# Four graph layers in one pipeline: the output's store moves to the head of the transfer queue's turn

## The diff under test

The block that stores OUT moves from the fifth place of the queue's turn to the first, ahead of the load of LNADJ2. Its waits and its transfer are the same, and so is everything on the other engines.

```diff
             def turn(t):
+                if t.has(6):
+                    t.apart()
+                    t.wait_ge(out_sb, t.now(6))
+                    t.wait_ge(out_stored, t.was(6), 16)
+                    v = t.i - (6)
+                    dst = out_dram[:, v] if t.fixed else out_dram[:, bass.ds(v, 1)].rearrange("t u g d -> t (u g) d")
+                    sp.dma_start(dst, OUT[:]).then_inc(out_stored, 16)
                 if t.has(2):
                     t.apart()
                     t.wait_ge(adj2_in, t.was(2), 16)
...
                     sp.dma_start(X0[:], x_src).then_inc(x_in, 16)
-                if t.has(6):
-                    t.apart()
-                    t.wait_ge(out_sb, t.now(6))
-                    t.wait_ge(out_stored, t.was(6), 16)
-                    v = t.i - (6)
-                    dst = out_dram[:, v] if t.fixed else out_dram[:, bass.ds(v, 1)].rearrange("t u g d -> t (u g) d")
-                    sp.dma_start(dst, OUT[:]).then_inc(out_stored, 16)
                 if t.has(4):
                     t.apart()
                     t.wait_ge(adj3_in, t.was(4), 16)
```

## The computation

```python
# layer 0: 8 heads
logits = einsum('bhqd,bhkd->bhqk', q, k) / sqrt(DK) + log(clip(adj, 1e-8))[:, None]
x = layer_norm(x + (softmax(logits) @ v) @ Wo.T + bo)
# layer 1: one head
scores = where(adj == 0, -1e18, einsum('bod,bid->boi', x @ Wq + bq, x @ Wk + bk) / sqrt(DFF))
x = layer_norm(x + (where(adj == 0, 0, softmax(scores)) @ x) @ Wc)
# layer 2: 8 heads
scores = einsum('bihd,bjhd->bhij', Q, K) / sqrt(hd) + (a[:, :, None] + c[:, None, :] + b_g + log(adj + 1e-9))[:, None]
x = softmax(scores) @ V + x
# layer 3: one head of rank one
f = x @ fc_w.T + fc_b
masked = f @ q_w.T + q_b + (f @ k_w.T + k_b).T + (1 - adj) * -1e9
out = softmax(leaky_relu(masked, 0.01)) @ f + x
```

## Baseline

| What | Before |
| --- | --- |
| median of 3 runs | 2153.69 us (2148.51 to 2156.01) |
| profiled execution, its own time and span | 2153.95 us, span 2152.2 us |
| TensorE busy (matmul), granted clock | 88%, 0.989 of full speed |
| VectorE, ScalarE, GpSimd busy | 80%, 78%, 47% |
| store of OUT, issue to landing | 64 of 256 KB, median 3.2 us |
| transfer queue's wait for VectorE's NM of layer 1, L985 (ahead of the load of BIAS1) | 356.3 us in 63 waits |

### Its profile

One profiled execution on the slowest core, in us unless ns is written; L12 is line 12 of the kernel. 1 busy time (PEld: TensorE's weight loads), 2 busy tenths in 40 slices (PEclk: granted clock), 3 DMA queues, 4 the chain that ended last, 5 costly groups with the idle time before them and its releaser, 6 DMA issues. The chain is left out here.

```text
span 2152.2 us, 66287 instructions
## 1 busy us (share of the span) xinstructions
PE 1892.5 (88%) x20264; PEld 1693.4 (79%) x20264; DVE 1732.0 (80%) x7890; ACT 1668.3 (78%) x5970; POOL 1013.7 (47%) x775
## 2 busy tenths in 40 slices
PE   5889899898898899898898899898898898898886
PEld 4778788788788788788788788788788788788775
DVE  3687887887888888888888888888888888888884
ACT  3777887887887887877877877877887877877873
POOL 1454554544544544544544544544544544544541
PEclk9999999999999999999999999999999999999997
DMA  3111111111111111111111111111111111111100
GB/s 108 33 38 32 46 35 41 46 34 42 46 32 44 46 32 42 48 32 41 49 32 41 49 32 41 49 32 41 49 32 41 49 32 41 49 32 41 44 23 25
DMA packets 115717, 88.33 MB, mean 41 GB/s; under 512 B 7520, under 2 KB 105824, under 8 KB 115680
## 3 DMA queue, kind: packets, MB, share of 16 engines
q1 hardware_dynamic: 114528, 85.49, 13.6%
q10 hardware_dynamic: 1152, 2.38, 0.3%
HBM read 71.06 MB, written 16.78 MB: 41 GB/s over the span
## 5 line engine op out<-in xcount | busy, mean ns | idle before, releaser
L649 ACT ACTIVATE E<-E,NM 128x128 f32<-128x128 f32 x2048 | 791.5, 389 | 64.0 <-DVE NM L818 64.0
L1104 POOL TENSOR_TENSOR E<-E,RS 128x1024 f32<-128x1024 f32 x256 | 513.5, 2006 | 309.0 <-DVE RS L990 170.3
L818 DVE CUSTOM_DVE_ANT_0 E<-score_ps,BIAS 128x128 f32<-128x128 f32 x2048 | 456.1, 282 | 44.4 <-PE score_ps L372 44.4
L649 ACT ACTIVATION_READ_ACCUMULATOR E<-E,NM 128x1 f32 x2048 | 386.2, 189 | 0.0
L1130 POOL TENSOR_TENSOR X<-Z,rows 128x512 f32<-128x512 f32 x64 | 81.6, 1274 | 643.4 <-ACT Z L760 643.4
L380 PE MATMUL score_ps<-ident,E 128*128 128x128 f32 x2048 | 273.4, 277 | 26.6 <-POOL E L1104 26.5
L380 PEld LDWEIGHTS score_ps<-ident,E 128*128 128x128 f32 x2048 | 234.4, 143 | 51.0 <-POOL E L1104 43.5
L372 PE MATMUL score_ps<-KT,QT 32*128 32x128 f32 x4096 | 150.2, 282 | 47.7 <-DVE NM L818 44.7
L372 PEld LDWEIGHTS score_ps<-KT,QT 32*128 32x128 f32 x4096 | 127.8, 186 | 70.1 <-issue 56.3
L818 DVE DVE_READ_ACCUMULATOR2_ANT NM<- 128x1 f32 x2048 | 166.1, 81 | 0.0
L314 PE MATMUL work<-XT_hi,s_wk_hi 128*128 128x256 f32 x512 | 149.8, 293 | 14.2 <-DVE XT L829 14.2
(11 more groups left out here) (178 smaller groups left out, 5921.5 us busy)
## 6 DMA issues: line engine op xcount, KB each, us to landing
X0T<-in_xt SPq DMA_DIRECT2D x64, 256.0 KB, 2.6
X<-in_x SPq DMA_DIRECT2D x64, 256.0 KB, 3.1
BIAS<-in_adj SPq DMA_DIRECT2D x128, 128.0 KB, 2.6
out<-OUT SPq DMA_DIRECT2D x64, 256.0 KB, 3.2
LNADJ<-in_adj SPq DMA_DIRECT2D x64, 128.0 KB, 2.1
M<-in_adj SPq DMA_DIRECT2D x64, 128.0 KB, 3.4
rows<-in_rows ACTq DMA_DIRECT2D x1, 768.0 KB, 10.3
raw_wk<-in_wts SPq DMA_DIRECT2D x2, 256.0 KB, 5.0
```

Source lines behind the costliest of these rows:

```text
L649: ins = nc.scalar.activation(E[l][:, r, m, g, :], E[l][:, r, m, g, :], ACT.Exp, scale=-1.0, bias=NM[l][:, j:j + 1], accum_out=SUM[l][:, j: ...
L818: ins = nc.vector.tensor_tensor_reduce(out=E[l][:, r, m, g, :], in0=score_ps[:, r, m, g, :], in1=bias[:, g * P:(g + 1) * P], scale=-1.0, s ...
L1104: return nc.gpsimd.tensor_tensor(E[l][:, 2 * u:2 * u + 2].rearrange("p r c g k -> p (r c g) k"), E[l][:, 2 * u:2 * u + 2].rearrange("p r c ...
```

## Forecast, written ahead of the run

The prediction took a software pipeline with turns of about 32.5 us, TensorE busy 88% of the span, and bounded the gain by TensorE's wait for GpSimd's multiply: 0.5 us in 60 turns, 30 us off 2152, so 2124 us, range 2106 to 2142.

## On the chip

The edit saved 1.3% of the run time.

The changed kernel takes 2122.84 us (median of 4 runs, 2120.56 to 2124.26) against 2152.27 us before (4 runs, one more than in the table ahead of the prediction, 2148.51 to 2156.01): the ratio is 0.987, with a 95% interval of 0.9853 to 0.9888. The profiled execution has a span of 2120.7 us at a granted clock of 0.992 of full speed (2.4 GHz), 31.5 us less than before. The clock does not account for this: the changed kernel's run with the lowest granted clock, 0.988, took 2124.26 us, and the run of the kernel before with the highest, 0.993, took 2148.34 us.

A forecast was written before the change was run, and what follows sets the result against it.

The forecast's parts named there:

- the earlier loads behind the store: Rival from the follow-ups: M3 and BIAS0 loads, issued 0.6 us earlier, bring the gain; no chance given.
- the multiply to end about 1.6 us earlier: GpSimd's multiply, awaiting VectorE's reciprocal after OUT, would end near 1103.7 instead of 1105.26.
- the predicted step: Gain per turn at TensorE's wait for GpSimd's multiply: 0.5 us in 60 turns, 30 us.
- way to no gain: Another dependence absorbs the gain or the store collides with loads: 2152 or up to 2160 us; chances 0.08 within 0.3%, 0.03 slower.
- the half microsecond: The 0.5 us gain per turn, which TensorE's wait for A1T or ScalarE's chain might take up.
- the named one: Route from VectorE's wait before OUT through its reciprocal and GpSimd's multiply to TensorE, bounded at 26.5 or 43.5 us.

## Afterwards

### Why the prediction was right

**The cause.** The prediction said that the time would fall because VectorE no longer waits for the previous store to land before it overwrites the one output buffer. That is what happened. The wait, 1.74 us in a turn and 96.3 us in all, is gone, and the kernel went from 2152.27 to 2122.84 us. That this wait is the cause, and not the earlier loads behind the store, was shown by leaving the queue's order alone and taking the wait away with a copy of the output on GpSimd: 2129.43 us, 22 us less than before, with all loads and the store issued in the old order and landing as before. It stays 6.6 us above the changed kernel. About half of that, 3.2 us, is lost ahead of the first operation of VectorE's loop turn, where the profile shows no wait; why, and where the rest goes, stays open.

**The size.** The prediction did not take the 96.3 us. It followed the wait from VectorE's reciprocal through GpSimd's multiply to TensorE, saw that TensorE waited there for only 0.46 us in a turn by its matmuls (26.5 us in all, and 43.5 us by its weight loads), took 0.5 us for 60 turns, and came to 30 us and 2124 us. It expected the multiply to end about 1.6 us earlier. It does, counted from A1T, the copy that VectorE makes just ahead of the output; 1.1 us of this only opened a gap ahead of TensorE, which was still at other work. The turn became 0.45 us shorter, from 32.39 to 31.94 us: this is the predicted step, a little smaller than the 0.5 us taken, and it gives 25.1 us over the 57 turns in the middle of the trace. The span fell by 31.5 us and the median time by 29.4. The other 6.4 us of the span lie ahead of these turns (2.0 us) and behind them (4.4 us). No run shows that they come from the wait: the stretch ahead of these turns differs by up to 3 us between the kernels measured here, and is shortest in the one that waits longest. So the mechanism and its size in a turn were right, and that 30 us came within 1 us of the total is in part luck.

**The threshold.** Kernels that differ in the place of the store or of a load ahead of it show how the wait turns into time:

| VectorE's wait for the landing, whole run | Turn, median of the middle 57 | Time |
| --- | --- | --- |
| none (store first) | 31.94 us | 2122.84 us |
| 13.8 us (store fourth) | 31.95 us | 2124.79 us |
| 52.9 us (store fifth, loads of M3 and X0 exchanged) | 31.94 us | 2125.61 us |
| 96.3 us (store fifth, the kernel before) | 32.39 us | 2152.27 us |
| 164.3 us (store last) | 33.55 us | 2214.92 us, one run |

The first 53 us of wait, 0.9 us in a turn, cost 3 us of time, and none of it in these turns; the next 43 us cost 27, and the last 68 us cost 63. A wait of 1.63 us (96.3 us in 59 waits) makes the turn 0.45 us longer than no wait does, and one of 2.78 us (164.3 in 59) makes it 1.61 us longer: in both, about 1.2 us of the wait are free and the rest counts one for one. No kernel had a wait between 0.9 and 1.6 us, so the threshold of 1.2 us is worked out and not seen.

**What could have held the gain back.** The prediction's way to no gain was that another wait takes up the half microsecond, or that the store collides with the loads of BIAS0 and M3. Neither came. TensorE's wait for A1T is 92.9 us in the changed kernel and was 92.7 us before, and ScalarE's wait for these transposes fell from 63.7 to 38.4 us. The store goes out at 1087.99, 2.0 us behind the last of these loads, and lands in 2.1 us instead of 3.2.

**What the prediction left out.** It named one route from VectorE's wait to TensorE. There is a second, through Y of layer 1, which also stands behind OUT on VectorE: TensorE's product with V writes the bank that Y is read from. TensorE did not wait there visibly in the kernel before, but with the store last it took more of the loss than the named one: 55.4 us of waits of TensorE for Y, while the waits for the multiply grew only from 26.5 to 35.2 us. It did not change the forecast, since neither holds up the turn when the store is early.

### What to carry to other kernels

In a pipeline with one output buffer, ask what each place in the transfer queue's turn waits for, not only when its data is ready: this store's data lay ready for most of a turn behind loads whose buffers came free late, and its landing then held up the next write. First and last place are neighbours when the turn repeats, yet 92 us apart here (2122.84 and 2214.92 us), because the first one stores the pair that has just been written and the last one the pair of a turn earlier. And size such a gain by the idle time of the last engine on the way, here 0.5 us of TensorE and not 1.74 us of VectorE: what an engine waits upstream is free until it uses up the slack downstream.

### What the runs showed of the hardware

The landing of the store differed with what the same queue issued just ahead of it. It took 2.1 us with nothing close ahead, 2.3 us behind a load of 128 KB, 2.4 us behind two loads of 128 KB, 3.2 us behind 128 KB and 256 KB, and 3.1 us behind all four of these loads (128, 256, 128 and 128 KB), all issued 0.6 us apart. So exchanging the load ahead of the store for a smaller one from behind it, with the store left in its place, was worth most of the gain here: 2125.61 us. The Trainium skill, "DMA: Bandwidth & Descriptors", section "Queues, rings and completion order", says that each DMA engine takes the descriptors of a queue in the order of its ring. These landings are in keeping with that, though no run here shows the order itself.

In the kernel with the copy on GpSimd, VectorE's small NMR of layer 1 took 0.54 us while the copy ran, and 0.16 us in the changed kernel. The kernel with the copy, timeline:

```profile
1094.60 0.61 POOL L1132 COPY OUTS<-OUT 128x512 f32<-128x512 f32 x1
1094.69 0.54 DVE L1069 SCALAR_TENSOR_TENSOR NMR<-MV,RSTD 128x2 f32<-128x2 f32 x1 [0.23 <-POOL RSTD L1127]
```

The changed kernel, the same operation:

```profile
1091.56 0.16 DVE L1068 SCALAR_TENSOR_TENSOR NMR<-MV,RSTD 128x2 f32<-128x2 f32 x1 [0.23 <-POOL RSTD L1126]
```

NMR ends at 1095.23, just behind the copy's end at 1095.21. The Trainium skill, "SBUF — State Buffer", section "SBUF: two separate sides", says that a VectorE operation with two inputs in SBUF and a GpSimd operation that reads SBUF share a pair of ports that one of them holds for its whole length. The rows agree with that. The 0.38 us cost the turn nothing here: VectorE's next operation, U, waits for TensorE in both kernels.

The same shows in the kernel before, with no copy added. VectorE's RS of layer 1, as small as NMR, takes 0.95 us (median) and 0.16 us in the one pair where GpSimd's multiply does not run beside it. In the other 63 it ends 0.01 to 0.02 us behind the multiply, as here at 1099.55 behind 1099.54:

```profile
1097.64 1.90 POOL L1104 TENSOR_TENSOR E<-E,RS 128x1024 f32<-128x1024 f32 x1 [2.73 <-DVE RS L990]
...
1098.60 0.95 DVE L1001 SCALAR_TENSOR_TENSOR RS<-NM,INV 128x2 f32<-128x2 f32 x1
```
